# Projection, gate search, scatters and feed-forward of a vision tower put into one interleaved stage

### Which function is being tuned?

```python
# h: [4, 3136, 256], the residual; a: the output of full attention
h = h + (a @ proj_w + proj_b)
z = layernorm(h)
# the feed-forward works on the half of each image's rows with the largest gate
weights = z @ wr + br                       # one number for each row
_, idx = top_k(weights, 1568)
sel_idx = idx[:, :1567]
sel = take_along_axis(z, sel_idx[:, :, None], axis=1)
y = gelu(sel @ w1 + b1) @ w2 + b2           # 256 -> 1024 -> 256
y = y * w_sel[..., None]
processed = zeros_like(z).at[batch_idx, sel_idx].set(y)
h = h + processed + z
```

### What was edited?

`project_out` and `ffn` become one block with a common order of "spots". In every spot each engine first does its part of the work that goes alongside (a half chunk of the projection, a step of the search of one image, three or four scatters), and from spot 33 on also an eighth of a feed-forward unit. The first 16 chunks take two spots each, ahead of the feed-forward; the other 12 chunks take one in every three spots alongside the first units. The search runs image by image, with 4 bits to a round (8 rounds and 5 further steps). The kept rows of all images form one list of 4 x 1568 = 6272 rows: 49 tiles of 128, in 12 units of four tiles and one of a single tile; an image's rows that are not kept go behind the whole list. ScalarE computes the normalised rows from scale and offset, straight into `pay`, which holds three images. The projection's bias is added by a one-row matmul into PSUM, and GpSimd's bias addition is gone. The sum for the output is formed in place in the residual's buffer, of which there are four. `xT` and `hT` have one buffer where there were two, and the hidden layer has two PSUM banks where it had four.

```diff
@@ -1247,267 +1247,142 @@
-UT = 98
-UNIT_ROWS = NQ * UT
-FFN_UNITS = (KEEP + 1) // UNIT_ROWS
-DIGIT = 3
+KEPT = KEEP + 1
+ROWS = 128
+UNIT_TILES = 4
+FFN_TILES = [UNIT_TILES] * (B * KEPT // ROWS // UNIT_TILES) + [B * KEPT // ROWS % UNIT_TILES]
+UNITS5 = len(FFN_TILES)
+DIGIT = 4
+BITS = [max(0, 31 - DIGIT * (k + 1)) for k in range(-(-31 // DIGIT))]
+WAYS = 1 << DIGIT
+STEPS = len(BITS) + 5
+PAYS = 3
+AROUND = 33
+SPOTS_UP = 4
+SPOTS_DOWN = 4
+SPOTS = SPOTS_UP + SPOTS_DOWN
+CHUNK_AT = [2 * m for m in range(16)] + [AROUND + 3 * k for k in range(CHUNKS - 16)]
+SCALE_BEHIND, NORM_BEHIND, BASE_BEHIND, GATE_BEHIND = 2, 3, 4, 5
+SEARCH_AFTER = [CHUNK_AT[PER_IMAGE * (b + 1) - 1] + GATE_BEHIND for b in range(B)]
+def aside():
+    half_at = {at + a: (m, a) for m, at in enumerate(CHUNK_AT) for a in range(2)}
+    step_at, scatter_at, scattered = {}, {}, []
+    for b in range(B):
+        spot, s = SEARCH_AFTER[b], 0
+        while s < STEPS:
+            spot += 1
+            for _ in range(2 if spot in half_at else 1):
+                if s < STEPS:
+                    step_at.setdefault(spot, []).append((b, s))
+                    s += 1
+        for i in range(TILES):
+            spot += i % (4 if b == 0 else 3) == 0
+            scatter_at.setdefault(spot, []).append((b, i))
+        scattered.append(spot)
+    return half_at, step_at, scatter_at, scattered
...
-        project_out(nc, d, pay, gate)
-        ffn(nc, d, pay, gate)
...
+        pay = sb("pay", [QT, PAYS * TILES, PAY])
+        gate = sb("gate", [QT, B, TILES])
+        w_proj = sb("w_proj", [128, CT, C])
+        bias_row = sb("bias_row", [1, 2, C])
...
+        aT = [sb(f"aT4{i}", [128, G, CH]) for i in range(3)]
+        h = [sb(f"h4{i}", [QT, NQ, C]) for i in range(4)]
...
+        xs = [sb(f"xs{i}", [ROWS, UNIT_TILES, PAY]) for i in range(3)]
+        xT = sb("xT5", [128, CT, UNIT_TILES * ROWS])
+        hT = sb("hT", [128, HT, UNIT_TILES * ROWS])
+        out = [sb(f"out5{i}", [ROWS, UNIT_TILES, C]) for i in range(2)]
+        ps_p = ps("ps_p", [128, 2, 512])
+        ps_c = ps("ps_c", [128, 512])
+        ps_x = ps("ps_x5", [128, 512])
+        ps_h = ps("ps_h5", [128, 2, 512])
         ps_y = ps("ps_y", [128, 2, 512])
...
+            def load_rows(u):
+                for b in range(images_of(u)):
                     sp.wait_ge(rows_in_slots[b], 16 * TILES)
                 if u >= 3:
+                    sp.wait_ge(out_out[(u - 3) % 2], 16 * tiles_done(u - 3))
+                at, n = ROWS * UNIT_TILES * u, FFN_TILES[u]
+                sp.dma_start(xs[u % 3][:, 0:n, :], d.slots[at:at + n * ROWS].rearrange("(r p) c -> p r c", p=ROWS)
...
+            for x in range(END):
+                if x - BASE_BEHIND in chunk_at:
+                    store(chunk_at[x - BASE_BEHIND])
+                if loaded < CHUNKS and x == CHUNK_AT[loaded] - 3:
+                    load(loaded)
+                    loaded += 1
+                for u in load_at.get(x, []):
+                    load_rows(u)
...
+            def add_base(m):
+                b, i = divmod(m, PER_IMAGE)
+                at = b % PAYS * TILES + NQ * i
+                pool.wait_ge(xn_ready, NQ * (m + 1))
+                nc.gpsimd.tensor_tensor(h[m % 4][:, :, :], h[m % 4][:, :, :], pay[:, at:at + NQ, 0:C],
+                                        ALU.add).then_inc(base_ready, 1)
...
+            def add_rows(u, half):
+                for r in range(2 * half, min(2 * half + 2, FFN_TILES[u])):
+                    pool.wait_ge(out_ready, UNIT_TILES * u + r + 1)
+                    if r == 0:
+                        for i in range(4):
+                            done = len([m for m in range(PER_IMAGE * images_of(u)) if m % 4 == i])
+                            pool.wait_ge(base_out[i], 16 * done)
...
+            for x in range(AROUND + SPOTS_UP):
+                if x == 4:
+                    tables()
+                spot(x)
+            for u in range(UNITS5):
+                for k in range(SPOTS):
+                    spot(unit_spot(u, k))
+                    if k in (2, 4):
+                        add_rows(u, k // 2 - 1)
...
+            def hidden(m, a):
+                if a == 0:
+                    pe.wait_ge(a_in[m % 3], 32 * (m // 3 + 1))
+                if m > 0:
+                    pe.wait_ge(p_kept, 2 * m - 1 + a)
+                nc.tensor.matmul(ps_p[0:QT, a, :], ones[0:1, :], bias_row[:, :, :].rearrange("p r c -> p (r c)"),
+                                 start=True, stop=False, skip_group_check=True)
+                for r in range(2):
+                    for c in range(CT):
+                        mm = nc.tensor.matmul(ps_p[0:QT, a, r * C:(r + 1) * C],
+                                              aT[m % 3][:, c, (2 * a + r) * QT:(2 * a + r + 1) * QT], w_proj[:, c, :],
+                                              start=False, stop=(c == CT - 1), skip_group_check=True)
+                mm.then_inc(p_ready, 1)
...
+            def spot(x):
+                steps = step_at.get(x, [])
+                for b, s in steps[:1]:
+                    count(b, s)
+                if x in half_at:
+                    hidden(*half_at[x])
+                for b, s in steps[1:]:
+                    count(b, s)
...
+            def up(u, t):
+                w = FFN_TILES[u] * ROWS
+                if t == 0:
+                    pe.wait_ge(x_kept, CT * (u + 1))
+                if HT * u + t >= 2:
+                    pe.wait_ge(h_kept, HT * u + t - 1)
                 for c in range(CT):
+                    mm = nc.tensor.matmul(ps_h[:, t % 2, 0:w], w_up[:, c, t * 128:(t + 1) * 128], xT[:, c, 0:w],
+                                          start=(c == 0), stop=(c == CT - 1))
+                mm.then_inc(h_ready, 1)
...
+            def down(u, r):
+                if u > 0 and r % 2 == 0:
+                    pe.wait_ge(y_kept, 2 * (u - 1) + r // 2 + 1)
...
             for u in range(UNITS5):
+                more = u + 1 < UNITS5
+                for r in range(SPOTS_DOWN):
+                    if r < FFN_TILES[u]:
+                        down(u, r)
+                    if r in (1, 2) and more:
+                        turn(u + 1, r - 1)
+                    spot(unit_spot(u, r))
+                for t in range(HT):
+                    if more:
+                        up(u + 1, t)
+                    if t % 2:
+                        spot(unit_spot(u, SPOTS_DOWN + t // 2))
...
+            def norm(m):
+                b, i = divmod(m, PER_IMAGE)
+                at = b % PAYS * TILES + NQ * i
+                act.wait_ge(off_ready, m + 1)
+                if b >= PAYS and i == 0:
+                    act.wait_ge(rows_in_slots[b - PAYS], 16 * TILES)
+                for r in range(NQ):
+                    nc.scalar.activation(pay[:, at + r, 0:C], h[m % 4][:, r, :], ACT.Identity, bias=off[m % 2][:, r:r + 1],
+                                         scale=rstd[m % 2][:, r:r + 1]).then_inc(xn_ready, 1)
...
+            def gelu(u, t):
+                w = FFN_TILES[u] * ROWS
+                if u > 0:
+                    act.wait_ge(y_ready, 2 * u)
...
+            def hidden(m, a):
+                if a == 0:
+                    dve.wait_ge(h_in[m % 4], 16 * (m // 4 + 1))
+                dve.wait_ge(p_ready, 2 * m + a + 1)
+                rows = h[m % 4][:, 2 * a:2 * a + 2, :].rearrange("p r c -> p (r c)")
+                nc.vector.tensor_tensor(rows, ps_p[0:QT, a, :], rows, ALU.add).then_inc(p_kept, 1)
...
+            def gates(m):
+                b, i = divmod(m, PER_IMAGE)
+                at = b % PAYS * TILES + NQ * i
+                if m > 0:
+                    dve.wait_ge(gate_ready, m)
+                for r in range(NQ):
+                    dve.wait_ge(xn_ready, NQ * m + r + 1)
+                    nc.vector.tensor_tensor_reduce(product[:, r, :], pay[:, at + r, 0:C], w_gate[:, :], 1.0, 0.0, ALU.mult,
+                                                   ALU.add, dots[:, r:r + 1]).then_inc(dots_ready, 1)
...
+            def trial_of(b, k):
+                then(b, nc.vector.tensor_tensor(trial[:, :], level[:, 0:1].bitcast(I32).broadcast_to([QT, WAYS]),
+                                                table[:, k, :], ALU.bitwise_or))
+                then(b, nc.vector.tensor_tensor(reached[:, :, :], sized[:, :].unsqueeze(1).broadcast_to([QT, WAYS, TILES]),
+                                                trial[:, :].bitcast(F32).unsqueeze(2).broadcast_to([QT, WAYS, TILES]),
+                                                ALU.is_ge))
+                then(b, nc.vector.tensor_reduce(counts[:, :], reached[:, :, :], AX.X, ALU.add))
...
+            def search(b, s):
+                dve.wait_ge(counted, STEPS * b + s + 1)
...
+            def spot(x):
+                steps = step_at.get(x, [])
+                for b, s in steps[:1]:
+                    search(b, s)
+                if x - SCALE_BEHIND in chunk_at:
```

(207 more changed lines are left out.)

486 lines of the change are left out of this document (170 added, 316 removed).

### What does the profiler show before the change?

One profiled execution on the slowest core, in us unless ns is written; L12 is line 12 of the kernel. 1 busy time (PEld: TensorE's weight loads), 2 busy tenths in 40 slices (PEclk: granted clock), 3 DMA queues, 4 the chain that ended last, 5 costly groups with the idle time before them and its releaser, 6 DMA issues. The chain is left out here.

```text
span 6850.3 us, 123297 instructions
## 1 busy us (share of the span) xinstructions
PE 5952.2 (87%) x37974; PEld 3529.1 (52%) x37974; DVE 4462.8 (65%) x8532; ACT 3207.0 (47%) x6574; POOL 4402.5 (64%) x1492
## 2 busy tenths in 40 slices
PE   2777767769999999999999999999999999442878
PEld 2666545545555555555555555555555554231555
DVE  2666633357777777777777777777777775684000
ACT  1444411106666665666666666666666666000111
POOL 0222222228888888888888888888888888443332
PEclk9999989969999999999999999999999999675988
DMA  1111144441101101111100100110110000332221
GB/s 38 45 42 44 39 140 163 155 124 44 32 15 33 46 15 33 30 32 33 30 24 24 46 24 23 33 39 23 33 32 20 17 15 8 104 112 65 46 47 24
DMA packets 217803, 323.95 MB, mean 47 GB/s; under 512 B 43392, under 2 KB 182628, under 8 KB 214244
## 3 DMA queue, kind: packets, MB, share of 16 engines
q1 hardware_dynamic: 201084, 295.76, 15.1%
q0 software_dynamic: 13568, 19.39, 1.5%
q10 hardware_dynamic: 2664, 2.62, 0.2%
HBM read 179.93 MB, written 137.35 MB: 46 GB/s over the span
## 5 line engine op out<-in xcount | busy, mean ns | idle before, releaser
L1193 DVE TENSOR_REDUCE tops<-ps_m 128x1 f32<-128x448 f32 (+1 forms) x5600 | 3120.5, 618 | 911.3 <-PE ps_m L1096 860.2
L1169 ACT ACTIVATE prob<-ps_s 128x448 f32<-128x448 f32 (+1 forms) x5600 | 2619.8, 550 | 1748.0 <-PE ps_s L1032 1708.7
L1002 POOL TENSOR_TENSOR tile_sum<-prob 128x1792 f32<-128x1792 f32 x448 | 1802.4, 4023 | 664.3 <-ACT prob L1169 664.0
L1032 PE MATMUL ps_s<-queries,keys 97*128 97x448 f32 (+1 forms) x5600 | 2200.2, 397 | 15.4 <-ACT prob L1169 7.6
L1096 PE MATMUL ps_m<-keys,queries 96*128 96x448 f32 (+1 forms) x5600 | 2092.2, 381 | 35.4 <-DMA keys<-k_parts 20.2
L1002 POOL TENSOR_TENSOR tile_sum<-tile_sum,prob 128x1792 f32<-128x1792 f32 x448 | 1807.8, 4035 | 31.8
L1032 PEld LDWEIGHTS ps_s<-queries,keys 97*128 97x128 f32 (+1 forms) x5600 | 1042.2, 187 | 1158.0 <-ACT prob L1169 660.7
L1048 PE MATMUL ps_o<-prob,values 128*32 128x448 f32 x11200 | 1343.1, 551 | 2.9 <-ACT prob L1169 1.2
L1096 PEld LDWEIGHTS ps_m<-keys,queries 96*128 96x128 f32 (+1 forms) x5600 | 1062.6, 190 | 240.2 <-DVE tops L1193 84.8
L257 POOL TENSOR_TENSOR logit<-logit,top 112x896 f32<-112x896 f32 x112 | 188.4, 1683 | 557.3 <-DVE top L374 557.3
L1060 PE MATMUL ps_d<-tile_sum,ones 128*32 128x448 f32 x3584 | 421.6, 542 | 3.2 <-POOL tile_sum L1002 3.2
(11 more groups left out here) (171 smaller groups left out, 4670.4 us busy)
## 6 DMA issues: line engine op xcount, KB each, us to landing
queries<-q_parts SPq DMA_DIRECT2D x288, 160.0 KB, 3.2
keys<-k_parts SPq DMA_DIRECT2D x96, 392.0 KB, 6.9
xT<-in_x SPq DMA_DIRECT2D x56, 224.0 KB, 2.5
window_out<-oT SPq DMA_DIRECT2D x56, 224.0 KB, 2.0
aT<-window_out SPq DMA_DIRECT2D x56, 224.0 KB, 3.7
hidden<-h SPq DMA_DIRECT2D x28, 448.0 KB, 4.4
q_parts<-hi SPq DMA_DIRECT2D x56, 224.0 KB, 1.9
q_parts<-lo SPq DMA_DIRECT2D x56, 224.0 KB, 2.0
```

Of the source, the lines that this page charges most:

```text
L1002: nc.gpsimd.tensor_tensor(tile_sum[k % 2][:, :, :], left, prob[:, t % SLOTS, :, :], ALU.add).then_inc(summed, 1)
L1032: mm = nc.tensor.matmul(o[:, 0:CH], keys[x.u][:, j, at:at + k], queries[x.v][:, j, own:own + CH], start=True, stop=not last, skip_group_ch ...
L1169: nc.scalar.activation(prob[0:k, t % SLOTS, j, :], ps_s[0:k, score_bank(x.hm, i), 0:CH], ACT.Exp).then_inc(exp_done, 1)
L1193: nc.vector.tensor_reduce(tops[0:rows, j, r - blocks[0], c:c + 1], ps_m[0:rows, e % MB, 0:CH], AX.X, ALU.max).then_inc(m_used, 1)
```

### How long did it take before?

| | |
|---|---|
| median of three runs | 6850.28 us |
| profiled execution | 6852.2 us, span 6850.3 us |
| whole span: PE / DVE / ACT / POOL busy | 87% / 65% / 47% / 64% |
| mean granted TensorE clock | 0.95 |
| from 5845 us: projection | to about 6209 us |
| then search | to about 6266 us |
| then scatters of the first image | to about 6310 us |
| then feed-forward, to the end | 6850 us |

### What did the forecast say?

VectorE was taken to bound the projection ahead, TensorE the feed-forward: 152 + 16 + 33 + 15 + 480 + 14 = 710 us against 1005, 295 us less. Predicted 6560 us, between 6500 and 6640; faster by over 0.2% at 0.97.

### Faster or slower?

The kernel now needs 4.8% less time.

The changed kernel took 6519.09 us (median of four runs, 6517.03 to 6522.59), the kernel before 6851.15 us in the runs beside it: ratio 0.9516, 95% interval 0.9499 to 0.9532, 332 us less. The forecast was 6560 us, between 6500 and 6640 us.

A forecast was written before the change was run, and what follows sets the result against it.

The forecast's parts named there:

- 440 us of work at full clock: Feed-forward on TensorE: 12.25 units make 358 us, twelve projection chunks add 62, counts 20.
- the allowance for the clock and for bubbles: Feed-forward: a clock near 0.93 and short bubbles raise 440 us to 480 us from the first unit on.
- a chunk was put at 5.2 us of TensorE: Beneath the feed-forward: twelve chunks at about 5.2 us, two bias matmuls included, add 62 us.
- a unit was put at 29.2 us: Feed-forward unit of four 128-row tiles: about 13.8 us up, 13.8 down and 1.6 for transposes.
- transposes priced at 1.6 us: Feed-forward: the transposes' share of a unit's 29.2 us on TensorE.
- lost time to its loads: Old feed-forward, 540 us, TensorE busy 435: the rest mostly TensorE waiting for rows to load behind earlier additions.
- the sum had 216 us: Ahead of the feed-forward: 152 us for 16 chunks, 16 start, 33 image 0's search, 15 last scatters and first load.
- 9.5 us predicted: Chunk ahead of the feed-forward: 7.2 us VectorE busy, plus serial reciprocal root and GpSimd's interference; 152 us for 16.
- VectorE's relief: Projection: VectorE loses the normalisation, 93 us over 28 chunks, leaving about 7.2 us busy a chunk.
- The side risks: In the spots: GpSimd's scatters come near TensorE's 5 us; the fixed order makes engines wait for the slowest; slower at 0.02.
- the 7.2 us at which the gain would have gone: Fixed order of spots: 141 spots at 7.2 us are 1015 us, and the kernel takes 6860 us.

### Why was the prediction right, and where its terms were off?

**No single step made the 332 us.** The largest is that projection, searches and scatters run beneath TensorE's feed-forward. With all of them put ahead of the feed-forward in the engines' common order the kernel took 6638.3 us instead of 6519.1, ratio 0.9678 against 0.9516 to the kernel before: 111 us (about 15 us either way). Even there the last image's 28 scatters, 35 us long, still ran beneath the first unit, so the whole overlap may be worth more. The other 221 us come without it: in that same kernel the feed-forward with its tail takes 379 us where it took 540, and the part ahead 414 us where projection, search and first scatters took 465 (212 us by these spans, 221 by the ratio).

**The feed-forward came out nearly as summed.** The prediction reckoned TensorE as the limit, with 440 us of work at full clock, and took 480 us for 12 to 13 units with 12 chunks and three searches in between. Measured were 460 us, 444 of them busy. That it is bound by TensorE was shown by cutting the same list into 64 tiles of 98 rows: 240 more matmul instructions and 30 more transposes cost 60 us, 54 of them busy time of TensorE. The step that was off is the allowance for the clock and for bubbles, a clock of 0.93 and 40 us in all: the granted clock of that stretch is 0.97, and in 20 us windows from 6080 to 6500 us it is 1.00 (the 2.4 GHz level) in 19 of 21. The other two, at 0.83 and 0.91, lie where the last image is scattered, and TensorE stands in them once for 3.6 us and twice for less than 2. That the 440 us came so close to 444 is in part luck: a chunk was put at 5.2 us of TensorE and takes 2 x (1.04 + 1.91) = 5.90 us at a granted clock of 1.00, some 8 us more for twelve, and a unit was put at 29.2 us and takes 28.42, some 10 us less for 12.25, mostly because transposes priced at 1.6 us take 0.88.

**The old feed-forward lost time to its loads, as the prediction said.** Each unit's load waited for GpSimd's additions of three units earlier. A fourth buffer alone, put into the kernel before, brought 69 us (6789.8 us, ratio 0.9899). The changed kernel has three buffers as before, but another order, which was not run by itself. The kernel before transposed two units ahead: between the second layer whose additions free a buffer and the transposes of the unit loaded into it stood one first layer, 10.5 us. The changed kernel transposes one unit ahead, between the row tiles of the second layer, and has 28.42 + 13.73 + 6.91 = 49 us of TensorE's work in that place; after the first load, of 13.3 us, TensorE waits for none. The changes of image, which kept 40 us of waits even with four buffers, are hidden too: an image's scatters come well ahead of the unit that needs them.

**Ahead of the feed-forward the sum had 216 us, measured were 198.** The term that was mis-sized is the chunk: 9.5 us predicted, 8.34 us measured where no search lies between, 16 x 1.16 = 19 us. The prediction took 7.2 us of VectorE's busy time for a chunk and put 2.3 us on top for the reciprocal root and for GpSimd's interference. The busy time is 7.04 us, but only 1.3 us stand beside it, because the interference, 2.0 us of the 2.13 us that a four-element instruction takes, is already inside the busy time. The prediction also credited VectorE's relief to the 93 us of normalisation that went to ScalarE, and the runs say otherwise. With the normalisation put back on VectorE the changed kernel lost only 21 us, about 1.1 us for each of the 16 chunks ahead. The bigger relief is that GpSimd no longer adds the bias: leaving just that addition (and with it the bias) out of the kernel before brought 58 us, about 2.0 us for each of 28 chunks, and the 112 normalising instructions fell from 93.2 to 38.7 us busy. VectorE had been standing while GpSimd read and wrote a full tile. In the old chunk of 12.03 us that happened twice, for about 2.0 and 2.1 us; in the new one it happens once.

The Trainium skill, "SBUF — State Buffer", section "SBUF: two separate sides", says that VectorE and GpSimd share one pair of ports that the first to start keeps for its whole instruction, against VectorE's fast two-port modes and, where the GpSimd instruction reads SBUF, its instructions with two SBUF inputs. The trace agrees: `off` has two SBUF inputs and takes 2.13 us beside a GpSimd addition of 2.17 us that began 0.06 us earlier. The same page of the Trainium skill, under "Who interferes with whom", names `tensor_scalar` among the operations that can enter a two-port mode; with GpSimd's bias addition gone, four of them took 1.38 us instead of 3.40 us.

**The side risks cost little.** GpSimd did come near its limit while it scattered, busy for 16 to 17 of 20 us, and while the middle images were scattered TensorE was mostly at 20 of 20 us in the same windows. While the last image was scattered it was not: from 6340 to 6360 us GpSimd is busy for 15.9 us and TensorE for 15.6, at a granted clock of 0.83, and the chain holds two stops of 6.4 and 6.5 us ahead of instructions of ScalarE whose releaser the profile doesn't name. With all chunks put ahead of the feed-forward such stops made 40 us of the chain. What causes them was not found. The fixed common order did not make every engine wait for the slowest: 141 spots took 4.75 us on average (670/141) and not the 7.2 us at which the gain would have gone.

The single terms do not add exactly to 332: 111 for the overlap, 60 for the tiles, 69 for the loads, 58 for the bias addition (measured on 28 chunks) and 21 for the normalisation make 319. The first, second and last were taken in the changed kernel and the other two in the kernel before, each is uncertain by 10 to 15 us, and that they come so near is no proof that nothing else counts. How much the search by image with fewer rounds brings was not run by itself.

### What carries over to other kernels?

When one stage is bound by TensorE and its neighbours by chains between other engines, a common order that puts the neighbours beneath it costs little more than their TensorE time; here 216 us in front became 94 us, 89 of them busy time of TensorE. Before that, look for the cheap part: a fourth buffer had a fifth of the gain. And read a long VectorE instruction beside GpSimd's timeline before pricing its removal: its busy time may be a wait that the next instruction inherits.

### What did the runs show of the hardware that was not expected?

- A VectorE instruction on 112x4 numbers took 2.13 us beside a GpSimd addition of 2.17 us on 112x1024, and ended with it; the same instruction took 0.15 to 0.16 us where no such addition ran beside it. Busy time in the profile includes such standing.
- The engine that stands pays in full: with the bias addition gone from GpSimd, 28 x 2.04 = 57 us were expected and 58 measured, so the whole of it, to within some 10 us, lay on the path.
- A bias row added by a matmul with one row of weights is not cheap: its two instructions of 512 columns took 1.04 us, beside 1.91 us for the eight instructions of 256 columns that do the projection of the same half chunk, both at a granted clock of 1.00.
- TensorE's stops cost twice in the old feed-forward: a fourth buffer took 45 us of waits away and another 19 us of TensorE's busy time for the same work. The second layer of most units went from 14.6 to 16.2 us down to 13.81 us, and the granted clock of the stretch rose from 0.90 to 0.93.
- In the changed kernel and in three of its variants (all chunks ahead, tiles of 98 rows, normalised rows on VectorE) the chain has stops of 6 to 16 us while GpSimd issues the last image's scatters back to back, and the profile names no releaser for them. The cause stays open.
